# Latent weight products on groups of 32 rows, and a later first feed-forward weight, in a perceiver layer kernel

## The chip, the cores and the metric

The kernel runs on one core of a Trainium2 chip. The metric is the time of one execution on the device in microseconds, lower is better.

## The reference

The input x holds 16 batches of 64 rows by 512 features, the context ctx_1024 16 batches of 1601 rows by 512. Three sub-layers follow one another, each on the normalised x and each added to x:

```
x = x + xattn(_layernorm(x), ctx)     # q = x Wq^T + bq; k, v = ctx Wk^T + bk, ctx Wv^T + bv; softmax(q k^T / sqrt(512)) v
x = x + attn(_layernorm(x))           # 16 heads of 32, causal, each head's q, k, v passed through 32x32 latent weights
    qkv = x @ c_attn_w.T + c_attn_b;  q_lat = q @ q2l_w.T + q2l_b;  k_lat, v_lat = k, v @ kv2l_w.T + kv2l_b
    rope(q_lat), rope(k_lat);  q_for_k = q_lat @ wqk_w.T + wqk_b;  y = softmax(q_for_k k_lat^T / sqrt(32)) v_lat
    y = (y @ l2o_w.T + l2o_b) @ cproj_w.T + cproj_b
x = x + ffn(_layernorm(x))            # bitlinear 512 -> 2048, gelu, bitlinear 2048 -> 512
bitlinear(x, W, b): w_scale = mean|W|; Wq = round(W / w_scale) clipped to -1..1, times w_scale;
                    x rounded to 8 bits by its row's maximum; xq @ Wq.T + b
```

## The kernel before

The 16 batches are worked in 8 pairs (2 x 64 = 128 rows). The main loop of each engine runs over iterations i = 0 to 7. Iteration i does the cross attention of pair i; from i = 1 on the self attention of pair k = i - 1; from i = 2 on the feed-forward of pair j = i - 2. A tail after the loop finishes the last pairs. Each engine's list of instructions is written by hand, engines wait for one another by semaphores (`wait_ge`), and each engine works strictly down its list. TensorE (PE) makes the products, VectorE (DVE) and ScalarE (ACT) copy out of PSUM and do the softmax and quantisation, GpSimd (POOL) some small steps, and the SyncE queue (SP) issues nearly all loads, also in one fixed order.

Cross attention of a pair: the context comes twice, as keys (four chunks of about 400 rows, each loaded as two halves of 0.82 MB into `key_ring`, four slots) and as values (13 tiles t = 0 to 12 of 0.52 MB, the last one of 80 rows, into `val_ring`, six slots). A key half's slot comes free when `score` has used it (semaphore s_half), a value's when `values` has (pv). `score(i, c)` multiplies chunk c (line 392), `probs` turns the exponentials (line 412), `values(i, first, end)` multiplies value tiles (line 405), `turn_x`, `query` and `project` stand at the end of the iteration.

Work that is done once, in iterations 0 and 1, is what the change touches:

- Latent units. The self attention's three 512 x 512 weights are multiplied by the 32 x 32 latent weights. `bd_raw` holds these as a 128 x 128 matrix with four copies on its diagonal. `lat_units` (line 577) makes 12 units u; unit u = 4r + m is four matmuls of 128 x 128 x 128, and fills one PSUM bank, which ACT (even u) or DVE (odd u) copies to `wlat_t`. The trace has two records for each such float32 matmul.
- Feed-forward weights. W1 comes in four blocks of 1.05 MB through four stages: `w2_raw` (stage 3), `b1_row` (2) and the two halves of `f_arena` (0 and 1). Their absolute values are summed (`abs_part` on ACT, `abs_rows` on DVE), PE adds the sums over the rows (`weight_mean`), DVE makes the scale (`weight_scale`), and `ternary(n, block, stage, loads)` turns one stage into -1, 0, 1 with two DVE instructions (lines 1247 and 1248) and counts the semaphore tern up. W2 then takes the same four stages: its load of block n waits for tern >= n + 1.

```
for n, (part, stage) in enumerate(((3, 3), (2, 2), (0, 0), (1, 1))):
    sp.wait_ge(sem("tern"), n + 1)
    load_weight(w2_in, part, stage)

for i in range(1, NP):
    load_keys(i, 2)
    load_keys(i, 3)
    if i == 1:
        load_vals(1, 0, VSLOTS)
```

These lines are SP's, and stand in both kernels: keys of pair 1's chunks 2 and 3 are issued behind all four W2 blocks. Before, W1's four loads stand ahead of pair 0's chunks 2 and 3; all four ternary blocks of W1 are made in iteration 0, in the order 3, 2, 0, 1.

Names in the views: `in_w` is W1 or W2, `w_raw` is w1_raw or w2_raw, `b_row` one of the row buffers, `in_ca` the three attention weights (into arena_a, k_bd and w1_raw), `in_cp` the output projection. At the end of iteration 1 PE runs `turn_x(2)`, then `a_probs(0)`, which waits for DVE's `att_norm` (lines 1184 and 1185).

## Time and profile before

| | |
|---|---|
| median of 3 runs | 556.2 us (554.13 to 557.58) |
| profiled execution, its time | 557.04 us |
| its span | 555.1 us |
| PE busy | 529.8 us (95%) |
| DVE busy | 347.8 us (63%) |
| ACT busy | 174.7 us (31%) |
| data moved | 128.18 MB, mean 231 GB/s |
| PE's idle time for values / keys / ACT's x1n_t | 10.3 / 1.8 / 1.9 us |

The span is what the trace covers, 1.9 us less than the execution's own time. Busy shares are means over the whole span; the first quarter of it differs from the rest in what the loads do, so it has to be read by stretches.

### The profile page before, as it was taken

To read this page: it belongs to the slowest core of one execution; us is meant where nothing else is said; L and a number is where in the kernel's file an instruction comes from. 1 tells how busy PE (TensorE), PEld (TensorE's weight loads), DVE (VectorE), ACT (ScalarE), POOL (GpSimd) and SP (SyncE) were. 2 spreads that over 40 slices of the span, in tenths; PEclk is the share of its full clock that TensorE was granted. 3 is DMA by queue.
4 is the path that set the end of the run, shared out by engine and by line. 5 is a ranking of instruction groups with operands and counts; after the bars stand their busy time and mean duration, and the time that the engine had idled before them with its cause. 6 is when DMAs were issued, how large, how long until landed. Compare 5 with 4: busy or idle time off the path is not lost.

```text
span 555.1 us, 8734 instructions
## 1 busy us (share of the span) xinstructions
PE 529.8 (95%) x3474; PEld 272.3 (49%) x3474; DVE 347.8 (63%) x712; ACT 174.7 (31%) x420; POOL 40.0 (7%) x49
## 2 busy tenths in 40 slices
PE   9999998979999999999999999999999999989976
PEld 5765253516444644536453644555453644444544
DVE  5346972985796267744795169735784269528786
ACT  0142115231245212440344114431253114521444
POOL 0000110000100011000200011001100011001010
PEclk9999999989999999999999999999999999999999
DMA  7999999996657835783666655692667560420001
GB/s 301 418 416 409 341 421 415 414 341 249 238 181 262 311 106 195 254 300 140 249 241 233 269 178 178 246 349 82 216 236 275 223 226 12 171 83 0 22 0 39
DMA packets 30761, 128.18 MB, mean 231 GB/s; under 512 B 3969, under 2 KB 4609, under 8 KB 29057
## 3 DMA queue, kind: packets, MB, share of 16 engines
q1 hardware_dynamic: 29280, 126.40, 61.0%
q10 hardware_dynamic: 1440, 1.22, 0.7%
q8 instruction: 28, 0.46, 0.3%
q14 instruction: 13, 0.10, 0.0%
HBM read 125.51 MB, written 2.10 MB: 230 GB/s over the span
## 4 chain that ended last, share of the span: by engine, by line
PE 71%; DMA 14%; DVE 12%; SPq 1%; ACT 1%; issue 1%; POOL 0%; DVEq 0%; ACTq 0%
PE psum L361 24%; PE psum L392 11%; PE psum L405 10%; DMA val_ring<-in_vals 8%; PE psum L356 5%; PE psum L509 4%; PE psum L565 4%; DVE small L1086 3%; DMA b_row<-in_w 3%; PE psum L604 3%; DMA key_ring<-in_keys 2%; PE psum L412 2%; DVE f_arena L1098 2%; PE psum L558 2%; DVE f_arena L1099 2%; PE psum L521 1%
## 5 line engine op out<-in xcount | busy, mean ns | idle before, releaser
L405 PE MATMUL psum<-val_ring,p_t 128*64 128x512 f32 (+1 forms) x416 | 99.2, 611 | 10.4 <-DMA val_ring<-in_vals 10.3
L392 PE MATMUL psum<-key_ring,qk_t 128*64 128x400 f32 (+1 forms) x512 | 92.9, 505 | 1.8 <-DMA key_ring<-in_keys 1.8
L405 PEld LDWEIGHTS psum<-val_ring,p_t 128*64 128x64 f32 (+1 forms) x416 | 26.8, 138 | 73.2 <-issue 44.0
L392 PEld LDWEIGHTS psum<-key_ring,qk_t 128*64 128x64 f32 x512 | 34.2, 136 | 52.9 <-issue 50.1
L361 PE MATMUL psum<-wlat_t,x1n_t 128*128 128x512 f32 x128 | 57.7, 596 | 2.0 <-ACT x1n_t L814 1.9
L872 ACT ACTIVATE arena_a<-arena_a,small 128x64 f32<-128x64 f32 x112 | 37.2, 333 | 33.9 <-DVE small L1157 33.9
L307 POOL TENSOR_TENSOR small<-small 128x1 f32<-128x1 f32 x24 | 17.6, 733 | 418.5 <-DVE small L1016 418.5
L361 PE MATMUL psum<-w_raw,f_arena 128*128 128x512 fp8e4 x192 | 43.6, 380 | 0.0
L361 PEld LDWEIGHTS psum<-wlat_t,x1n_t 128*128 128x128 f32 x128 | 23.7, 190 | 27.5 <-issue 24.5
L814 ACT ACTIVATE x1n_t<-psum 128x512 f32<-128x512 f32 x15 | 8.9, 596 | 73.6 <-PE psum L356 73.6
L361 PEld LDWEIGHTS psum<-w_raw,f_arena 128*128 128x128 bf16 x192 | 18.3, 98 | 27.2 <-issue 7.5
L361 PE MATMUL psum<-xn_t,wqk_fold 128*128 128x128 f32 x256 | 29.9, 275 | 0.0
L361 PEld LDWEIGHTS psum<-xn_t,wqk_fold 128*128 128x128 f32 x256 | 29.3, 192 | 0.5 <-issue 0.5
L361 PE MATMUL psum<-wv_t,scores 128*128 128x512 f32 x64 | 29.5, 604 | 0.0
L509 PE MATMUL psum<-wlat_t,x1n_t 128*64 128x256 f32 x256 | 29.3, 380 | 0.0
L565 PE MATMUL psum<-wout_t,qf_t 128*128 128x512 f32 x64 | 28.8, 592 | 0.0
L850 ACT ACTIVATE f_arena<-f_arena 128x512 f32<-128x512 f32 x24 | 15.1, 631 | 42.6 <-DVE f_arena L1079 42.6
L1114 DVE TENSOR_TENSOR arena_a<-psum,blat_row 128x512 f32<-128x512 f32 x16 | 11.0, 688 | 24.8 <-PE psum L361 24.8
L1387 DVE TENSOR_TENSOR x<-psum,xb 128x512 f32<-128x512 f32 x8 | 5.5, 692 | 31.1 <-PE psum L361 31.1
L1198 DVE TENSOR_SCALAR_CACHE_REDUCE scores<-psum 128x400 f32<-128x400 f32 (+1 forms) x32 | 18.3, 571 | 10.4 <-PE psum L392 10.4
L814 ACT ACTIVATE f_arena<-psum 128x1024 bf16<-128x1024 bf16 (+1 forms) x15 | 14.3, 991 | 32.7 <-PE psum L451 32.7
L356 PE MATMUL psum<-ident,arena_a 128*128 128x128 f32 x160 | 22.7, 279 | 1.2 <-ACT arena_a L878 0.8
(216 smaller groups left out, 737.1 us busy)
## 6 DMA issues: line engine op xcount, KB each, us to landing
val_ring<-in_vals SPq DMA_DIRECT2D x96, 512.0 KB, 6.3
key_ring<-in_keys SPq DMA_DIRECT2D x48, 800.0 KB, 6.9
key_ring<-in_keys SPq DMA_DIRECT2D x16, 802.0 KB, 6.3
f_arena<-in_w SPq DMA_DIRECT2D x4, 1024.0 KB, 17.0
val_ring<-in_vals SPq DMA_DIRECT2D x8, 320.0 KB, 5.0
f_arena<-in_fold SPq DMA_DIRECT2D x4, 512.0 KB, 5.3
x_in<-in_x SPq DMA_DIRECT2D x8, 256.0 KB, 2.5
w_raw<-in_w SPq DMA_DIRECT2D x2, 1024.0 KB, 19.1
```

The costliest lines, as they stand in the source:

```text
L307: nc.gpsimd.tensor_tensor(col(ln_cols[n] + 9), col(ln_cols[n] + 8), col(half), ALU.pow).then_inc(sem(f"ln{n}_rstd"), 1)
L356: mm = nc.tensor.transpose(bank[:, m * P:(m + 1) * P], src(m), ident[:, :])
L361: mm = nc.tensor.matmul(bank, lhs(n), rhs(n), start=(n == 0), stop=(n == k - 1))
L392: mm = nc.tensor.matmul(bank[b * T:(b + 1) * T, 0:KEYS[c]], qk_t[:, 2 * h + kk, b * T:(b + 1) * T], key_unit(c, h)[:, kk, b, :], start=(h ...
L405: mm = nc.tensor.matmul(banks[0][b * T:(b + 1) * T, :], p_t[0:r, t, b * T:(b + 1) * T], val_ring[0:r, n % VSLOTS, b, :], start=(t == 0), s ...
L509: mm = nc.tensor.matmul(to, x1n_t[:, m, b * T:(b + 1) * T], w[:, :, e, :], start=(m == 0), stop=(m == KC - 1))
L565: mm = nc.tensor.matmul(bank, ya_t[:, m, :], wout_t[:, m, :], start=(m == 0), stop=(m == KC - 1))
L604: mm = nc.tensor.matmul(banks[m], fold_raw[:, k, 0, m * P:(m + 1) * P], fold_raw[:, k, 1, :], start=(k == 0), stop=(k == KC - 1))
L814: return nc.scalar.activation(to, at, ACT.Copy)
L872: done = nc.scalar.activation(att[:, h, :], att[:, h, :], ACT.Exp, bias=col(a_neg + h), accum_out=col(a_sum + h))
L1086: last = vec.tensor_reduce(f.col(h_max + n), f.hidden[:, n * D:(n + 1) * D], AX_X, ALU.max, apply_absolute_value=True)
L1198: vec.tensor_scalar(scores[:, KOFF[c]:KOFF[c] + KEYS[c]], banks[c % 2][:, 0:KEYS[c]], 1.0, None, ALU.mult, ALU.max, accum_out=col(m_grp + ...
```

## The change

1. `lat_units(r)` makes the units of one weight r together, from matmuls of 32 rows: each of the old matmuls becomes four, one for each group g of 32 rows, with 32 columns moving instead of 128. Group g writes into bank g of the four, so all four units of an r are finished together, and the copies to `wlat_t` write runs of 32 elements (`lat_dst`, `lat_src`). The number of matmuls goes from 48 to 192.
2. SP's order: pair 0's first six values now stand ahead of its key chunks 2 and 3, and W1's four blocks behind these keys and `in_cp`. In iteration 1 the values 6 to 12 of pair 1 stand ahead of pair 2's key chunks 0 and 1.
3. DVE: ternary blocks 0 and 1 of W1 move from iteration 0 to iteration 1, the first behind `score_out(1, 1)`, the second behind `latent_out(0, 1)`. The two `abs_rows` go to the second half of iteration 0, and the scale of W2 from ahead of `score_out(1, 2)` to behind `probs_out(1, 3)`.
4. ACT: the sums of W1 go behind pair 0's `probs_out`, and all eight of W2 behind `xt_out`, which they stood half ahead of.
5. PE: `weight_mean(0)` goes between the values 9 and 10 of pair 0, `weight_mean(1)` behind `probs(1, 3)`.

SP's queue where W2's blocks and pair 1's keys are issued, in the kernel before (in_w2 is W2, in_vals the values, each with the buffer it goes to):

```order
L218 DMA key_ring<-in_keys 128x1600 [waits s_half] x2
L236 DMA w2_raw<-in_w2 128x2048 [waits tern]
L236 DMA b1_row<-in_w2 128x2048 [waits tern]
L236 DMA f_arena<-in_w2 128x2048 [waits tern] x2
L218 DMA key_ring<-in_keys 128x1600 [waits s_half] x4
L227 DMA val_ring<-in_vals 128x1024 [waits pv] x6
L233 DMA x_in<-in_x 128x512 [waits xb,xn]
L218 DMA key_ring<-in_keys 128x1604 [waits s_half] x2
L218 DMA key_ring<-in_keys 128x1600 [waits s_half] x2
L227 DMA val_ring<-in_vals 128x1024 [waits pv] x6
L227 DMA val_ring<-in_vals 80x1024 [waits pv]
```

The same place in the changed kernel:

```order
L222 DMA key_ring<-in_keys 128x1600 [waits s_half] x2
L240 DMA w2_raw<-in_w2 128x2048 [waits tern]
L240 DMA b1_row<-in_w2 128x2048 [waits tern]
L240 DMA f_arena<-in_w2 128x2048 [waits tern] x2
L222 DMA key_ring<-in_keys 128x1600 [waits s_half] x4
L231 DMA val_ring<-in_vals 128x1024 [waits pv] x6
L237 DMA x_in<-in_x 128x512 [waits xb,xn]
L231 DMA val_ring<-in_vals 128x1024 [waits pv] x6
L231 DMA val_ring<-in_vals 80x1024 [waits pv]
L222 DMA key_ring<-in_keys 128x1604 [waits s_half] x2
L222 DMA key_ring<-in_keys 128x1600 [waits s_half] x2
```

Only the seven values and the four key halves of pair 2 have changed places in this stretch; the W2 blocks wait for tern as before, with pair 1's key halves (x4) behind them.

DVE at the start of iteration 1, before: from the second score chunk to the third.

```order
L1198 TENSOR_SCALAR scores,small<-psum 128x400 [waits s_half]
L1114 TENSOR_TENSOR arena_a<-psum,blat_row 128x512 [waits a_q]
L1114 TENSOR_TENSOR arena_a<-psum,blat_row 128x512 [waits a_k]
L1236 TENSOR_REDUCE small<-psum 128x1 [waits w_sum]
L1237 TENSOR_SCALAR small<-small 128x1 [waits dve_step]
L1238 TENSOR_SCALAR small<-small 128x1 [waits dve_step]
L1239 TENSOR_SCALAR small<-small 128x1
L1240 TENSOR_SCALAR small<-small 128x1
L1198 TENSOR_SCALAR scores,small<-psum 128x400 [waits s_half,w_mean]
```

And in the changed kernel:

```order
L1213 TENSOR_SCALAR scores,small<-psum 128x400 [waits s_half]
L1262 TENSOR_SCALAR w1_raw<-f_arena,small 128x2048 [waits stage_hid]
L1263 SCALAR_TENSOR_TENSOR w1_raw<-f_arena,small,w1_raw 128x2048 [waits dve_step]
L1129 TENSOR_TENSOR arena_a<-psum,blat_row 128x512 [waits a_q]
L1129 TENSOR_TENSOR arena_a<-psum,blat_row 128x512 [waits a_k]
L1262 TENSOR_SCALAR w1_raw<-f_arena,small 128x2048 [waits stage_bf]
L1263 SCALAR_TENSOR_TENSOR w1_raw<-f_arena,small,w1_raw 128x2048 [waits dve_step]
L1213 TENSOR_SCALAR scores,small<-psum 128x400 [waits s_half]
```

The two ternary blocks (rows with w1_raw) now stand ahead of and behind the two `latent_out` (blat_row), and the five steps of W2's scale are gone from here.

The diff, cut to these places:

```diff
@@ -169,8 +169,12 @@
             at = (c % 2 * 2 + h) * 4 * KEYS[0]
             return key_ring[:, at:at + 4 * KEYS[c]].rearrange("p (k b s) -> p k b s", k=2, b=PAIR)
 
-        def lat_dst(n):
-            return wlat_t[:, n % KC, (n // KC) * D:(n // KC + 1) * D]
+        def lat_dst(u):
+            r, g = divmod(u, GH)
+            return wlat_t[:, :, r * D:(r + 1) * D].rearrange("p m (c g l) -> p g m c l", g=GH, l=HD)[:, g, :, :, :]
+
+        def lat_src(u):
+            return unit_bank(u).rearrange("p (m c l) -> p m c l", m=KC, c=KC)
 
         N_LAT, N_OUT = 3 * KC, KC
         BOUT = N_LAT + N_OUT
@@ -242,19 +246,19 @@
             load_keys(0, 1)
             for r in range(3):
                 sp.dma_start(ca_raw[r], ca_in[r]).then_inc(sem(f"ca_in{r}"), 16)
+            load_vals(0, 0, 6)
+            load_keys(0, 2)
+            load_keys(0, 3)
+            sp.wait_ge(sem("unit"), KC)
+            sp.dma_start(cp_t, cp_in).then_inc(sem("cp_in"), 16)
             load_weight(w1_in, 3, 3)
             load_weight(w1_in, 2, 2)
             sp.wait_ge(sem("fold"), KC)
             sp.wait_ge(sem("accs"), 2)
             load_weight(w1_in, 0, 0)
             load_weight(w1_in, 1, 1)
-            load_keys(0, 2)
-            load_keys(0, 3)
-            sp.wait_ge(sem("unit"), KC)
-            sp.dma_start(cp_t, cp_in).then_inc(sem("cp_in"), 16)
-            load_vals(0, 0, VSLOTS)
             load_x(1)
-            load_vals(0, VSLOTS, NT)
+            load_vals(0, 6, NT)
             sp.dma_start(wv_t[:, :, :], wv_in).then_inc(sem("wv_in"), 16)
             load_keys(1, 0)
             load_keys(1, 1)
@@ -270,9 +274,13 @@
                     load_vals(1, 0, VSLOTS)
                 if i + 1 < NP:
                     load_x(i + 1)
+                if i == 1:
+                    load_vals(i, VSLOTS, NT)
+                if i + 1 < NP:
                     load_keys(i + 1, 0)
                     load_keys(i + 1, 1)
-                load_vals(i, VSLOTS, NT)
+                if i > 1:
+                    load_vals(i, VSLOTS, NT)
                 if j is not None:
                     sp.wait_ge(sem("res"), j + 1)
                     sp.dma_start(out_pairs[j], x2s[j % NX][:, :]).then_inc(sem(f"stored{j % NX}"), 16)
@@ -566,17 +574,22 @@
                 if end == KC:
                     mm.then_inc(sem("a_o"), 1)
 
-            def lat_units(first, end):
-                for u in range(first, end):
-                    r, m = divmod(u, KC)
-                    if m == 0:
-                        pe.wait_ge(sem(f"ca_in{r}"), 16)
-                    if u >= 6:
-                        wait_unit(pe, u - 6)
+            def lat_units(r):
+
+                pe.wait_ge(sem(f"ca_in{r}"), 16)
+                if r > 0:
+                    for u in range(4 * r - 6, 4 * r - 2):
+                        if u >= 0:
+                            wait_unit(pe, u)
+                for m in range(KC):
                     for c in range(KC):
-                        mm = nc.tensor.matmul(unit_bank(u)[:, c * P:(c + 1) * P], ca_raw[r][:, c, m * P:(m + 1) * P],
-                                              bd_raw[:, min(r, 1), :], start=True, stop=True)
-                    mm.then_inc(sem("unit"), 1)
+                        for g in range(GH):
+                            rows = slice(g * HD, (g + 1) * HD)
+                            at = (m * KC + c) * HD
+                            mm = nc.tensor.matmul(unit_bank(GH * r + g)[:, at:at + HD], ca_raw[r][rows, c, m * P:(m + 1) * P],
+                                                  bd_raw[rows, min(r, 1), rows], start=True, stop=True)
+                            if m * KC + c == KC * KC - 1:
+                                mm.then_inc(sem("unit"), 1)
 
             def out_units():
                 pe.wait_ge(sem("cp_in"), 16)
...
@@ -654,9 +668,6 @@
                         f_hidden(j, n)
                 if k is not None:
                     a_latent(k, 1, banks[7])
-                if i == 1:
-                    pe.wait_ge(sem("qk"), 2)
-                    weight_mean(1, banks[5])
                 score(i, 2)
                 if j is not None:
                     pe.wait_ge(sem("fh_out"), 4 * j + 4)
@@ -664,14 +675,10 @@
                     f_turn_hidden(j, 1, banks[4])
                 score(i, 3)
                 if i == 0:
-                    lat_units(2 * KC, N_LAT)
-                    pe.wait_ge(sem("s_out"), 4)
-                    weight_mean(0, banks[1])
+                    lat_units(2)
                 if k is not None:
                     pe.wait_ge(sem("k_out"), k + 1)
                     a_values(k, banks[7])
-                    if i == 1:
-                        pe.wait_ge(sem("w_mean"), 2)
                     a_turn(k, "a_qt", q_lat, banks[5])
                     pe.wait_ge(sem("q_out"), k + 1)
                     a_turn(k, "a_kt", k_lat, banks[6])
@@ -698,6 +705,9 @@
                 else:
                     wait_unit(pe, 6 + 3)
                 probs(i, 3)
+                if i == 1:
+                    pe.wait_ge(sem("s_out"), 4 * i + 4)
+                    weight_mean(1, banks[1])
                 if k is not None:
                     pe.wait_ge(sem("kt_out"), k + 1)
                     a_query(k, banks[6])
...
@@ -715,7 +727,10 @@
                 if j is not None and i < NP - 1:
                     pe.wait_ge(sem("pt_dve"), 2 * i + 2)
                     f_out(j, banks[5])
-                values(i, 6 if i == 0 else 5, NT)
+                if i == 0:
+                    values(i, 6, 10)
+                    weight_mean(0, banks[1])
+                values(i, 10 if i == 0 else 5, NT)
                 if i == 0:
                     wait_unit(pe, BOUT - 2)
                     wait_unit(pe, BOUT - 1)
...
@@ -906,15 +925,8 @@
             for i in range(NP):
                 k, j = stages_of(i)
                 if i == 0:
-                    for which, stage in enumerate((3, 2)):
-                        for part in range(2):
-                            abs_part(0, which, part, stage, 1)
                     for u in range(0, 2 * KC, 2):
                         unit_out(u)
-                if i == 1:
-                    for which, stage in ((0, 3), (1, 2)):
-                        for part in range(2):
-                            abs_part(1, which, part, stage, 2)
                 if k is not None:
                     xt_out(k, banks[7])
                 if j is not None:
@@ -922,7 +934,7 @@
                     hq_out(j, 0, banks[3])
                     hq_out(j, 1, banks[4])
                 if i == 1:
-                    for which, stage in ((2, 0), (3, 1)):
+                    for which, stage in enumerate((3, 2, 0, 1)):
                         for part in range(2):
                             abs_part(1, which, part, stage, 2)
                 act.wait_ge(sem("c_bias"), i + 1)
@@ -939,6 +951,9 @@
                 probs_out(i, 2)
                 if i == 0:
                     load(bout_row[:, :], row("cpb"), "bout_in")
+                    for which, stage in enumerate((3, 2)):
+                        for part in range(2):
+                            abs_part(0, which, part, stage, 1)
                     for u in range(N_LAT, BOUT):
                         unit_out(u)
                 if k is not None:
...
@@ -1304,11 +1319,12 @@
                     score_out(i, 1)
                     for u in range(1, 2 * KC, 2):
                         unit_out(u)
-                    abs_rows(2, 0)
                 if j is not None:
                     xq_out(j, banks[2])
                 if i > 0:
                     score_out(i, 1)
+                if i == 1:
+                    ternary(0, 0, 0, 1)
                 if k is not None:
                     latent_out(k, 0)
                 if j is not None:
@@ -1319,14 +1335,12 @@
                 if k is not None:
                     latent_out(k, 1)
                 if i == 1:
-                    weight_scale(1, banks[5])
+                    ternary(0, 1, 1, 1)
                 score_out(i, 2)
                 if k is not None:
                     if k == 0:
                         dve.wait_ge(sem("consts_in"), 32)
                     rotate(k, 0)
-                if i == 0:
-                    abs_rows(3, 1).then_inc(sem("abs_dve"), 1)
                 score_out(i, 3)
                 row_max(i)
                 if k is not None:
@@ -1338,6 +1352,8 @@
                     unit_out(11)
                 probs_out(i, 1)
                 probs_out(i, 3)
+                if i == 1:
+                    weight_scale(1, banks[1])
                 dve.wait_ge(sem("exp"), i + 1)
                 vec.reciprocal(col(e_rec), col(e_sum)).then_inc(sem("c_rec"), 1)
                 if i == 1:
@@ -1349,17 +1365,17 @@
                 if 0 < i < NP - 1:
                     norm_x(i + 1)
                 if i == 0:
-                    weight_scale(0, banks[1])
                     dve.wait_ge(sem("cp_in"), 16)
                     dve.wait_ge(sem("cols"), 1)
                     step(vec.tensor_tensor(cp_acc, cp_t[:, 0, :], cp_t[:, 1, :], ALU.add))
                     step(vec.tensor_tensor(cp_acc, cp_acc, cp_t[:, 2, :], ALU.add))
                     vec.tensor_tensor(cp_acc, cp_acc, cp_t[:, 3, :], ALU.add).then_inc(sem("cp_acc"), 1)
+                    abs_rows(2, 0)
+                    abs_rows(3, 1).then_inc(sem("abs_dve"), 1)
+                    norm_x(1)
                     dve.wait_ge(sem("unit"), N_LAT)
+                    weight_scale(0, banks[1])
                     ternary(0, 3, 3, 1)
-                    ternary(0, 2, 2, 1)
-                    norm_x(1)
-                    ternary(0, 0, 0, 1)
                 if i == 1:
                     ternary(1, 0, 0, 2)
                 if j is not None and i < NP - 1:
@@ -1372,7 +1388,7 @@
                 if k is not None:
                     att_out(k, banks[6])
                 if i == 0:
-                    ternary(0, 1, 1, 1)
+                    ternary(0, 2, 2, 1)
                 if i == 1:
                     ternary(1, 1, 1, 2)
                 if i + 1 < NP:
```

## Rows read from the trace of the kernel before

**Rows 1.** The page's sections 1 and 2: engines' busy time; GB/s in 40 slices.

```profile
PE 529.8 (95%) x3474; PEld 272.3 (49%) x3474; DVE 347.8 (63%) x712; ACT 174.7 (31%) x420; POOL 40.0 (7%) x49
...
GB/s 301 418 416 409 341 421 415 414 341 249 238 181 262 311 106 195 254 300 140 249 241 233 269 178 178 246 349 82 216 236 275 223 226 12 171 83 0 22 0 39
```

**Rows 2.** Stretches: length, busy time and instructions of each engine, PEclk, DMA share, GB/s.

```profile
110.00:120.00 10.00, 7.70 (x28) 2.03 (x26) 9.09 (x13) 3.62 (x22) 1.11 (x2) 0.83 1.03 391
...
130.00:140.00 10.00, 10.00 (x65) 5.51 (x65) 5.53 (x9) 0.60 (x1) 0.93 (x1) 1.00 0.39 138
...
116.00:120.00 4.00, 3.80 (x12) 1.12 (x12) 3.20 (x6) 3.62 (x22) 1.11 (x2) 0.57 1.04 368
```

**Rows 3.** PE's timeline in iteration 0: start us, us, instructions, [idle before].

```profile
32.58 3.84 PE L577 MATMUL psum<-v_bd,arena_a 128*128 128x128 f32 x32
36.26 3.74 PE L577 MATMUL psum<-v_bd,k_bd 128*128 128x128 f32 x32
40.75 1.56 PE L392 MATMUL psum<-key_ring,qk_t 128*64 128x400 f32 x8 [0.76 <-DMA key_ring<-in_keys]
...
48.02 3.84 PE L577 MATMUL psum<-v_bd,w_raw 128*128 128x128 f32 x32
...
67.92 2.29 PE L405 MATMUL psum<-val_ring,p_t 128*64 128x512 f32 x8 [1.09 <-DMA val_ring<-in_vals]
```

**Rows 4.** PE's timeline in iteration 1, same columns.

```profile
84.57 0.66 PE L356 MATMUL psum<-ident,arena_a 128*128 128x128 f32 x4
87.10 7.13 PE L361 MATMUL psum<-wlat_t,x1n_t 128*128 128x512 f32 x16 [1.88 <-ACT x1n_t L814]
...
94.29 5.59 PE L392 MATMUL psum<-key_ring,qk_t 128*64 128x400 f32 x32
...
106.61 1.94 PE L405 MATMUL psum<-val_ring,p_t 128*64 128x512 f32 x8
...
115.08 1.08 PE L405 MATMUL psum<-val_ring,p_t 128*64 128x512 f32 x4 [2.10 <-DMA val_ring<-in_vals]
...
126.34 1.04 PE L356 MATMUL psum<-ident,arena_a 128*128 128x128 f32 x8
```

**Rows 5.** SyncE's timeline in iteration 1: start us, us spent issuing, loads.

```profile
70.23 4.72 SPq L236 DMA_DIRECT2D f_arena<-in_w  x2
80.64 4.36 SPq L218 DMA_DIRECT2D key_ring<-in_keys  x4
```

**Rows 6.** VectorE's timeline: ternary block, latent_out, weight_scale's first and last, probs_out, att_norm.

```profile
70.93 1.28 DVE L1247 TENSOR_SCALAR w_raw<-f_arena,small 128x2048 fp8e4<-128x2048 f32 x1
72.24 2.35 DVE L1248 SCALAR_TENSOR_TENSOR w_raw<-f_arena,small,w_raw 128x2048 fp8e4<-128x2048 f32 x1
...
94.28 0.69 DVE L1114 TENSOR_TENSOR arena_a<-psum,blat_row 128x512 f32<-128x512 f32 x1 [2.74 <-PE psum L361]
94.88 0.15 DVE L1236 TENSOR_REDUCE small<-psum 128x1 f32<-128x8 f32 x1
...
95.39 0.14 DVE L1240 TENSOR_SCALAR small<-small 128x1 f32<-128x1 f32 x1
...
105.41 0.87 DVE L195 COPY p_t<-psum 128x512 f32<-128x512 f32 x2
...
122.59 1.22 DVE L1185 TENSOR_TENSOR arena_a<-arena_a,small 128x1024 f32<-128x1024 f32 x1
```

**Rows 7.** From issue to landing: line 239's first loads, then pair 0's last value.

```profile
DMA to landing us min/median/max: 3.7/5.3/7.6
...
DMA to landing us min/median/max: 5.6/5.6/5.6
```

**Rows 8.** PE's groups, form by form: records, busy us and mean ns.

```profile
L531 PE MATMUL psum<-k_bd,qf_t 32*64 32x64 f32 x512 | 7.3, 230 | 0.0
...
L612 PE MATMUL psum<-ones,qf_t 128*128 128x1 f32 x8 | 1.0, 240 | 0.0
```

**Rows 9.** The page's section 5: ACT's copies to x1n_t.

```profile
L814 ACT ACTIVATE x1n_t<-psum 128x512 f32<-128x512 f32 x15 | 8.9, 596 | 73.6 <-PE psum L356 73.6
```

17 lines of the change are left out of this document (12 added, 5 removed).

## The prediction

> **What bounds the kernel now.** The page's busy shares come first: PE 95%, DVE 63% [rows 1]. PE is the bound over the whole, so normally only PE work or PE waits count. The GB/s by slices changes that for the beginning: from slice 2 to slice 8 (14 to 111 us) the loads run at 409 to 421, except 341 in slice 5, and never reach that again [rows 1]. The stretches agree: from 110 to 120 us the DMA share is 1.03, from 130 to 140 it is 0.39 [rows 2]. So until the end of iteration 1 (126 us) PE runs behind a full pipe of loads, and after it PE runs by itself. PE's waits show the same: in iteration 0 it waits for key halves of chunks 2 and 3 and for a value [rows 3], in iteration 1 for ACT's x1n_t (1.88 us) and for values (2.10 us at 115.08) [rows 4]. Everything that the change does lies before 137 us. The question is therefore by how much the start of `a_probs` in iteration 1, at 126.34 us before [rows 4], shifts; behind it the program is the same and PE-bound, so I carry that shift to the end.
>
> **Iteration 0: little to gain.** The same bytes are loaded before pair 0's last value as before; only their order changes. Ahead of key chunk 2 stand 3.15 MB of values instead of 4.2 MB of W1, 1.05 MB less; at 415 GB/s (the mean of slices 2 to 4 in rows 1) that is 2.5 us, so the first half, waited for until 40.75 us [rows 3], lands at about 38.2. But W1 now stands ahead of values 6 to 12, and the last of these decide the end of the iteration: before, PE waits until 67.92 us for value 11 [rows 3], and value 12, issued at 63.4 us behind its ring slot, takes 5.6 us [rows 7] to 69.0. With PE earlier at value 6 the slot of value 12 is free earlier, the pipe in front of it is as full. I take 1.0 us of gain, bounds 0 and 2.5.
>
> **The units.** Before, 48 matmuls take 3.84 + 3.74 + 3.84 us [rows 3], about 11.3. Now 192 matmuls, 384 records, each with 32 rows, 128 stationary columns and 32 moving ones, the four groups in turn. No row shows this form. The nearest with 32 rows and changing groups is line 531: 512 records in 7.3 us, 14 ns each [rows 8], which gives 5.5 us; but its stationary operand has 64 columns. The nearest for 128 columns with next to nothing moving is line 612, 8 records in 1.0 us, the last of them 0.24 long, so (1.0 - 0.24) / 7 = 109 ns from one to the next [rows 8]: four groups side by side would give 384 x 109 / 4 = 10.5 us, none side by side 42 us. If the two records of one instruction wait for each other and the next group for both, two are under way at a time, and it is 21 us. I take 10.5, nearer to line 531 in form and to line 612 in columns. The 0.8 us gained on PE are worth nothing by themselves: PE is waiting for loads here anyhow, 1.8 us in all for key halves and 1.09 us for a value [rows 3]. The Trainium skill, TensorEngine Tiling (Array Packing), section Instruction Overhead, says of trn2 that a matmul with one column moving has the latency of one with 60, and advises against taking the tiling factor from a dimension that is already small. Here the moving dimension shrinks from 128 to 32; that rule would put at least 60 cycles, 25 ns at 2.4 GHz, on each record, 9.6 us for 384 without overlap. Line 531's 14 ns per record [rows 8] already lie below such a floor, so the trace bears it out only for matmuls that don't overlap.
>
> **Iteration 1, ACT.** The transposes that end at 84.57 + 0.66 = 85.23 us are followed by a copy of 0.6 us [rows 9], but PE waits until 87.10 [rows 4], since ACT is still summing W2. With the sums behind it the wait is about 0.65 us: 1.2 us gained. `a_latent(0, 1)` then ends at 87.10 + 7.13 - 1.0 - 1.2 = 92.0 us (94.2 before).
>
> **The new wait.** This is the term that decides. SP issues pair 1's key chunks 2 and 3 behind W2's last block, which waits for the fourth ternary block. Before, that block ends at 72.24 + 2.35 = 74.6 us [rows 6], and the key halves are issued from 80.64 us [rows 5], 13.6 us before `score(1, 2)` starts at 94.29 [rows 4]. Now the fourth block stands behind the second `latent_out`, which can't start before `a_latent(0, 1)` ends. DVE: 92.0 + 0.6 (latent_out, 0.69 less the overlap with the next) + 3.7 (70.93 to 74.59 [rows 6]) = 96.3 us. Queued behind SP's wait are one W2 block, the four key halves, pair 1's first six values, x, and the other seven. The loads issued until then have landed, so the pipe starts empty. An empty pipe's first load of 0.52 MB needs 3.7 us [rows 7], that is 1.26 us of transfer and 2.4 of latency. W2's block and a key half, 1.05 + 0.82 MB, take 2.4 + 4.5 us: first key half at 103.3. PE stands from 92.0 to 103.3, 11.3 us. The other three halves come 2.0 us apart, at 109.2, and the last fourth of `score` (5.59 / 4) ends at 110.6 us. PE's clock may fall in the wait: behind the 2.10 us wait of before the four microseconds from 116 were granted 0.57 of the full 2.4 GHz on average, mostly 1.2 GHz [rows 2]; here the halves come slower than PE works at full speed, so this costs at most 1 us. I take 111.0, against 94.29 + 5.59 = 99.9 before: +11.1 us.
>
> **What is given back, and what ends last.** Two paths lead from there to `a_probs`.
> PE's path: values start 6.7 us later as before (106.61 - 99.88), at 117.7. They took 19.7 us up to `a_probs`, waits included [rows 4]. Now pair 2's key halves, 3.28 MB or 7.9 us of loads, are out of their way. Without waits 13 values take 0.93 each (1.94 for two, overlap taken off) and the scores between them 0.9 [rows 8]: 13.0, and 0.5 for `turn_x`. The last value's load can't be issued before value 6 is done, and lands 5.6 us later [rows 7], 1.2 us too late. Sum 14.7, so 132.4: 5.0 us of the 11.1 are given back.
> DVE's path: from the end of `score(1, 3)` DVE works with hardly a gap through the rotation, the copies (105.41), two ternary blocks of W2, the mask and maximum, the next pair's norm and a third ternary block to the end of `att_norm` at 122.59 + 1.22 = 123.8 us [rows 6], 23.9 us behind 99.9. It was 2.5 us ahead of `a_probs`. The scale of W2, moved into this path, adds 0.65 us to it (94.88 to 95.39 + 0.14 before [rows 6]). None of it is given back: 111.0 + 23.9 + 0.65 = 135.6 us. DVE ends last, and PE waits 3.2 us for it. Shift of `a_probs`: 135.6 - 126.3 = +9.3 us.
> The clock: behind that second wait a fall like that at 116 us [rows 2] would cost (1 - 0.57) x 4 = 1.7 us of PE-bound work. One follows waits of 1.2 and 3.2 us here, one of 2.10 before; I take 1.0 of 0 to 1.7.
> Sum: +10.3. The profiled execution would go from 557.0 to 567.3 us. It is 0.8 above the median of the runs; on the median 556.2 the change gives 566.5.
>
> **The rivals.**
> (a) DVE does not end last, because it had more play than I see. Then PE's path holds, +6.1: 562.3 us. For it speaks that some DVE waits of before lie inside the 23.9; against it, that the blocks stand back to back there.
> (b) Faster: the keys come in time. This is the same spot with the other outcome: if the fourth ternary block ended by 85 us (11 us before my estimate), the 7.9 us of key loads taken out of the values' way would count in full, PE's path would end 7 us earlier, and DVE's path, 2.2 us earlier and 0.65 longer, would decide at 97.7 + 23.9 + 0.65 = 122.2, a shift of -4.1: 552.1 us. For it speak the saturated loads and the 2.10 us wait; against it, that the block stands behind a product of PE that ends at 92.0.
> (c) The row groups don't overlap: 21 us (or 42) in place of 11.3 is 9.7 (31) more PE work in iteration 0, where 2.9 us of waits can take some: +6.8 (28) on top, 573 us (594).
> (d) The stall is shorter, since several loads in flight share the engines and the first key half doesn't wait for all of W2's block: up to 2.5 us less, and with (a) +3.6: 559.8 us, close to no change.
>
> **Chances and range.** My forecast 0.60, (a) 0.14, (b) 0.07, (c) 0.10, (d) 0.09. The range 559 to 573 takes in (a), (d) and the forecast with its bounds (gain in iteration 0 of 0 to 2.5, clock 0 to 1.7, latency), and leaves out (b) and most of (c). One per cent, about what a measurement of this kernel can tell from no change, is 5.6 us: slower than 561.8 is 0.81 (the forecast, (c), most of (a)), within 0.12, faster 0.07.
>
> **What the profile after would show.** PE idle some 11 us ahead of the third score chunk of iteration 1, ended by a key load; SP issuing W2's last block at about 96 us and GB/s dropping ahead of it; value waits of iteration 1 down to about 1 us; PE waiting some 3 us for DVE's att_norm at 132 to 136 us; and units that take about 10.5 us in all. I am wrong if the third ternary block or the fourth ends much before 92 us, if the keys land within 4 us of their issue, or if the 20 us after iteration 1 hold play that takes the shift back.

## The result and the profile after

The changed kernel takes 574.83 us (median of 4 runs, 574.38 to 575.25) against 555.55 for the kernel before (4 runs, 554.13 to 557.58), a ratio of 1.033 with an interval of 1.029 to 1.038. The profiled execution went from 557.04 to 574.69 us, +17.65, where +10.3 was forecast; that time lies above the whole range of 559 to 573.

The page of the changed kernel, sections 1 and 2, beside [rows 1]:

```profile
PE 539.8 (94%) x3762; PEld 279.7 (49%) x3762; DVE 347.2 (61%) x712; ACT 174.8 (31%) x420; POOL 40.0 (7%) x49
...
PEclk9977999699999999999999999999999999999989
...
GB/s 309 413 414 364 249 403 133 272 308 350 395 236 244 235 248 228 173 257 304 126 191 253 327 99 213 233 300 180 231 246 223 262 191 40 147 98 0 21 1 37
```

Two things are new. PE is busy 10 us longer, though its waits were what the change was expected to alter, and the clock row has 7s in the third and fourth slice (29 to 57 us) and a 6 in the eighth (100 to 115 us, where PE stands for 11 us). And the pipe of loads, full before, has two holes: the fifth slice (249) and the seventh (133). A kernel whose PE busy time grows by 10 us for the same products has either dearer instructions or a lower clock; here it is the clock. PE's timeline of iteration 0, to be laid beside [rows 3] (start, us, instructions, wait before it):

```profile
32.93 4.34 PE L589 MATMUL psum<-v_bd,arena_a 32*128 32x32 f32 x128
38.23 7.05 PE L589 MATMUL psum<-v_bd,k_bd 32*128 32x32 f32 x128 [0.96 <-DVE wlat_t L1240]
45.21 7.75 PE L400 MATMUL psum<-key_ring,qk_t 128*64 128x400 f32 x32
52.89 3.87 PE L589 MATMUL psum<-v_bd,w_raw 32*128 32x32 f32 x128
56.70 3.03 PE L420 MATMUL psum<-ident,scores 128*128 128x128 f32 x13
...
75.85 0.66 PE L364 MATMUL psum<-ident,xn 128*128 128x128 f32 x4
```

The same set of 64 matmuls takes 4.34, 7.05 and 3.87 us, and the score chunks and transposes behind them are long too (7.75 and 3.03 us, against 5.59 and 1.62 for the same instructions at full clock in the kernel before). `turn_x` starts at 75.85 us. Before, it started at 70.14. The stretches of PE alone (length, busy time and records, granted clock, DMA share, GB/s) show what lengthens them:

```profile
34.00:36.00 2.00, 2.00 (x81) 0.99 1.02 418
36.00:38.00 2.00, 1.27 (x28) 0.50 1.03 418
...
48.00:50.00 2.00, 2.00 (x10) 0.60 1.03 426
...
56.00:58.00 2.00, 2.00 (x30) 0.61 0.08 29
58.00:60.00 2.00, 2.00 (x11) 0.54 0.00 0
```

TensorE is granted 0.50, that is 1.2 of 2.4 GHz, from 36.0 to about 49.6 us and again from about 56.4 to 59.8 us. The finer stretches show that it isn't a wait that brings it down:

```profile
35.00:35.50 0.50, 0.50 (x28) 1.00 1.02 421
35.50:36.00 0.50, 0.50 (x26) 0.95 1.04 426
36.00:36.50 0.50, 0.50 (x20) 0.50 1.00 410
```

At 36.0 us PE has been at work without a gap since before 32.93, 3 us of it on the new 32-row matmuls, and the 0.96 us wait for DVE comes only at 37.3. In the last two rows of the longer stretches the DMA engines stand still as well (0.08 and 0.00). SyncE's timeline says why: the values' ring is full, and its next place comes free when PE has used value 0, which it starts on at 59.66 us. The same view shows the queue of iteration 1, as in [rows 5]:

```profile
60.85 9.27 SPq L231 DMA_DIRECT2D val_ring<-in_vals  x7
...
95.27 8.83 SPq L240 DMA_DIRECT2D f_arena<-in_w  x2
104.15 2.14 SPq L222 DMA_DIRECT2D key_ring<-in_keys  x4
```

PE in iteration 1, to be laid beside [rows 4]:

```profile
92.31 7.13 PE L369 MATMUL psum<-wlat_t,x1n_t 128*128 128x512 f32 x16 [0.69 <-ACT x1n_t L829]
110.61 7.48 PE L400 MATMUL psum<-key_ring,qk_t 128*64 128x400 f32 x32 [11.17 <-DMA key_ring<-in_keys]
...
125.00 1.94 PE L413 MATMUL psum<-val_ring,p_t 128*64 128x512 f32 x8
...
135.05 1.08 PE L413 MATMUL psum<-val_ring,p_t 128*64 128x512 f32 x4 [1.11 <-DMA val_ring<-in_vals]
...
142.74 1.06 PE L364 MATMUL psum<-ident,arena_a 128*128 128x128 f32 x8 [1.30 <-DVE arena_a L1200]
```

And DVE there, to be laid beside [rows 6]: the second `latent_out`, the fourth ternary block and `att_norm`.

```profile
99.48 0.69 DVE L1129 TENSOR_TENSOR arena_a<-psum,blat_row 128x512 f32<-128x512 f32 x1 [2.74 <-PE psum L369]
100.08 1.28 DVE L1262 TENSOR_SCALAR w_raw<-f_arena,small 128x2048 fp8e4<-128x2048 f32 x1
101.40 2.35 DVE L1263 SCALAR_TENSOR_TENSOR w_raw<-f_arena,small,w_raw 128x2048 fp8e4<-128x2048 f32 x1
...
141.37 1.23 DVE L1200 TENSOR_TENSOR arena_a<-arena_a,small 128x1024 f32<-128x1024 f32 x1
```

The chain of the stall reads off these rows: `a_latent(0, 1)` ends at 99.4, the block behind `latent_out` at 103.75, SyncE issues W2's last block and the keys at 104, PE starts on the first half 6.5 us later and has stood for 11.17 us. SyncE's waits for the third and fourth ternary block (W2's third block is issued from 95.27 us, the fourth at 104) are the second hole in the loads. `a_probs` starts at 142.74 against 126.34, +16.4 us of the +17.65. Near the end of the kernel there is one more difference:

```profile
553.07 0.40 PE L443 MATMUL psum<-ident_b,key_ring 128*128 128x128 bf16 x4 [2.67 <-DVE key_ring L1083]
554.25 5.30 PE L369 MATMUL psum<-w_raw,key_ring 128*128 128x512 fp8e4 x16
```

Before, the same wait (2.66 us) was followed by the same product in 3.61 us at the full clock; here the clock is at 0.50 from 556 to 558 and it takes 5.30. That is +1.7, and -0.4 stays for everything else.

### The profile page after: what moved, and what is told of

Same layout as the page of the kernel before. It is cut to its first block, busy times and chain, and to the rows that moved or that the text cites. A ratio compares the mean times of both kernels' runs of the same rounds, so it can differ in the third digit from the quotient of the medians.

```text
span 572.7 us, 9312 instructions
## 1 busy us (share of the span) xinstructions
PE 539.8 (94%) x3762; PEld 279.7 (49%) x3762; DVE 347.2 (61%) x712; ACT 174.8 (31%) x420; POOL 40.0 (7%) x49
## 4 chain that ended last, share of the span: by engine, by line
PE 75%; DVE 16%; DMA 6%; issue 1%; ACT 0%; POOL 0%; DVEq 0%; SPq 0%; POOLq 0%
PE psum L369 24%; PE psum L400 14%; PE psum L413 9%; DMA val_ring<-in_vals 5%; PE psum L364 4%; PE psum L517 4%; PE psum L573 4%; DVE small L1101 3%; PE psum L589 3%; PE psum L617 2%; PE psum L420 2%; DVE f_arena L1113 2%; PE psum L566 1%; DVE f_arena L1114 1%; DVE w_raw L1263 1%
## 5 line engine op out<-in xcount | busy, mean ns | idle before, releaser
L400 PE MATMUL psum<-key_ring,qk_t 128*64 128x400 f32 (+1 forms) x512 | 96.3, 522 | 11.2 <-DMA key_ring<-in_keys 11.2
L413 PE MATMUL psum<-val_ring,p_t 128*64 128x512 f32 (+1 forms) x416 | 97.6, 602 | 7.4 <-DMA val_ring<-in_vals 7.3
L400 PEld LDWEIGHTS psum<-key_ring,qk_t 128*64 128x64 f32 x512 | 35.7, 141 | 64.7 <-issue 63.2
L369 PEld LDWEIGHTS psum<-wlat_t,x1n_t 128*128 128x128 f32 x128 | 23.7, 190 | 26.3 <-issue 24.5
L364 PEld LDWEIGHTS psum<-ident,arena_a 128*128 128x128 f32 x160 | 17.3, 141 | 13.2 <-issue 13.2
```

The costliest lines, as they stand in the source:

```text
L364: mm = nc.tensor.transpose(bank[:, m * P:(m + 1) * P], src(m), ident[:, :])
L369: mm = nc.tensor.matmul(bank, lhs(n), rhs(n), start=(n == 0), stop=(n == k - 1))
L400: mm = nc.tensor.matmul(bank[b * T:(b + 1) * T, 0:KEYS[c]], qk_t[:, 2 * h + kk, b * T:(b + 1) * T], key_unit(c, h)[:, kk, b, :], start=(h ...
L413: mm = nc.tensor.matmul(banks[0][b * T:(b + 1) * T, :], p_t[0:r, t, b * T:(b + 1) * T], val_ring[0:r, n % VSLOTS, b, :], start=(t == 0), s ...
```

## The experiments

All are compared with runs of the kernel before made in between on the same chip: median 556.99 us (13 runs) for full rows, row groups alone and the two with keys first; 556.94 (17) for thin matmuls, group by group, two groups and two moves; 556.31 (23) for ballast, block earlier, all three and values first. The number to look at in the profile is the start of `a_probs`, 126.34 before and 142.74 after.

**Units back on 128 rows, the rest changed.**

```diff
-lat_units(0)
-lat_units(1)
+lat_units(0, 2 * KC)
...
-lat_units(2)
+lat_units(2 * KC, N_LAT)
```

> The changed kernel with the twelve latent units made by 48 matmuls of 128 rows again; load order and places of the ternary blocks stay changed. Theory A (the 32-row matmuls bring TensorE's clock down in iteration 0, and that is what the forecast missed): granted clock 1.00 from 30 to 60 us, values of pair 0 end at 69 to 71 us in place of 75.9, key stall in iteration 1 still 10 to 12 us, time 565 to 568. Rival B (pair 0's first values take the ring early, the pipe of loads runs dry at 55 us and that delays iteration 0): the gap in the loads before 61 us and the end of pair 0's values stay within 2 us of the changed kernel's, time 572 to 575.

569.95 us (568.48 to 571.06), ratio 1.023 (1.019 to 1.028). PE's timeline at the units, and one stretch of its clock:

```profile
33.63 3.84 PE L581 MATMUL psum<-v_bd,arena_a 128*128 128x128 f32 x32
37.31 3.74 PE L581 MATMUL psum<-v_bd,k_bd 128*128 128x128 f32 x32
...
46.50 3.84 PE L581 MATMUL psum<-v_bd,w_raw 128*128 128x128 f32 x32
```

```profile
36.00:38.00 2.00, 2.00 (x21) 1.00 1.01 416
```

And PE behind the key wait:

```profile
103.65 8.24 PE L396 MATMUL psum<-key_ring,qk_t 128*64 128x400 f32 x32 [11.21 <-DMA key_ring<-in_keys]
```

The clock stays at 1.00 up to the key wait. `turn_x` starts at 69.54, 0.6 us earlier than before the change; the loads go on at 402 and 412 GB/s from 56 to 60 us; the key wait is 11.21 us; `a_probs` starts at 136.54, +10.2. So all that the diff does apart from the row groups costs about what the forecast had for the whole (+9.3 at this point), and the row groups cost 142.74 - 136.54 = 6.2 us. Its time is above the 565 to 568 that was expected; the drop near the end of the kernel is here as well (5.30 us for the same product) and makes 1.7 us of that.

**Row groups alone, on the kernel before:** its queues and order, with the new `lat_units`, `lat_dst` and `lat_src`.

```diff
-lat_units(2 * KC, N_LAT)
+lat_units(2)
```

> The kernel before with the 32-row units alone; load order and ternary blocks as before. Theory A: the clock falls to 1.2 GHz within a few us of the first 32-row matmuls here too, the units take 14 us or more in place of 11.3, pair 0's values end 3 to 6 us later; part of it is given back by value waits of iteration 1, time 557 to 561. Rival B (the load order is needed for the delay): clock stays at 1.00, time 554 to 556.5.

565.75 us (564.20 to 568.80), ratio 1.017 (1.011 to 1.022). PE's timeline, the second set and `turn_x`:

```profile
38.30 7.05 PE L585 MATMUL psum<-v_bd,k_bd 32*128 32x32 f32 x128 [0.96 <-DVE wlat_t L1239]
...
76.70 0.66 PE L360 MATMUL psum<-ident,xn 128*128 128x128 f32 x4
```

The three sets take 4.19, 7.05 and 3.77 us, the clock is 0.50 from about 36.3 to 50.0 us and again from 56.8 to 60.3, the DMA share is 0.00 from 58 to 60 here too, `turn_x` starts 6.6 us later than before, and `a_probs` at 132.21: +5.9. At this point the cost of the row groups is about the same with the old queue order as with the new. The time is a miss, though: 557 to 561 was expected, and the median is 8.8 us above the kernel before, not 5.9. The profiled execution, at 568.80 the slowest of the four, lost the rest behind 490 us, where its clock is 0.86 and 0.80 in the stretches 490 to 500 and 500 to 510 and falls again behind 540; why it falls there is not shown. The first of the two holes in the loads therefore belongs to the clock, and not to the moved loads.

**Thin but full height; and 32 rows, group by group.** Two kernels ask which property of the units brings the clock down. In the first each matmul keeps its 32 moving columns but uses all 128 rows; in the second the 32-row matmuls are issued one group after the other, so that neighbours share a row group.

```diff
-mm = nc.tensor.matmul(unit_bank(GH * r + g)[:, at:at + HD], ca_raw[r][rows, c, m * P:(m + 1) * P],
-                      bd_raw[rows, min(r, 1), rows], start=True, stop=True)
+mm = nc.tensor.matmul(unit_bank(GH * r + g)[:, at:at + HD], ca_raw[r][:, c, m * P:(m + 1) * P],
+                      bd_raw[:, min(r, 1), rows], start=True, stop=True)
```

```diff
-for m in range(KC):
-    for c in range(KC):
-        for g in range(GH):
+for g in range(GH):
+    for m in range(KC):
+        for c in range(KC):
```

> The changed kernel with the same 192 unit matmuls of 32 moving columns, but each over all 128 rows (the other rows of the latent matrix are zero, so the products are the same). No two can run side by side. Theory A1 (what brings the clock down is that only 32 rows work at a time): granted clock stays 1.00 through the units, although each weight r takes longer, 128 records at about 100 ns, 13 us. Rival A2 (what brings it down is that only 32 columns move per weight load, whatever the height): clock falls in the units here too, and a weight takes 20 us or more from there on.

> The changed kernel with the 32-row unit matmuls sorted by row group: all 16 of group 0, then group 1, and so on, so that neighbours never lie in different groups but at three places. If groups really overlap in the changed kernel (33 ns per record there at full clock), a weight r takes 100 ns per record here, 13 us at full clock, more when the clock falls; if the 33 ns come from the low height and not from overlap, 4.3 us as in the changed kernel.

One run each, 634.20 and 631.70 us. The first set of each in PE's timeline, full height first, and the clock of each:

```profile
33.72 24.16 PE L589 MATMUL psum<-v_bd,arena_a 128*128 128x32 f32 x128
```

```profile
34.00:36.00 2.00, 2.00 (x21) 1.00 1.05 429
36.00:38.00 2.00, 2.00 (x18) 0.86 0.99 410
38.00:52.00 14.00, 14.00 (x68) 0.50 0.32 129
```

```profile
33.66 21.75 PE L589 MATMUL psum<-v_bd,arena_a 32*128 32x32 f32 x128
```

```profile
34.00:36.00 2.00, 2.00 (x20) 1.00 1.03 419
...
38.00:40.00 2.00, 2.00 (x11) 0.50 1.02 419
```

Both have 20 to 21 records in 2 us at the full clock, 100 ns from one to the next, and fall to 0.50 during the first set (at about 37.4 and 37.3 us), PE working without a gap. They stay there for the rest of the set, 14 us and more of work without a gap. Low height isn't needed for the fall, nor is the overlap of groups; of the two theories for the full height, the one that puts it on the 32 moving columns holds. And the overlap in the changed kernel is real: 92 records in the 2.5 us from 33.0 to 35.5, 27 ns each, where the same matmuls in group order need 100.

**Two groups of 64 rows, 64 columns moving.**

```diff
-for g in range(GH):
-    rows = slice(g * HD, (g + 1) * HD)
...
+for h in range(2):
+    rows = slice(2 * h * HD, 2 * (h + 1) * HD)
...
```

> The changed kernel with the units made on two groups of 64 rows with 64 moving columns: 96 matmuls. Both theories of the clock lie between: if the clock falls by how little of the array works, this has twice the work per record of the 32-row form, and the fall comes later or not at all; a weight r takes 64 records at about 55 ns, 3.5 us, at full clock. If it stays at 1.00 iteration 0 ends at 69 to 71 us as with 128 rows; if it falls as in the changed kernel, at 74 to 76.

One run, 574.38 us. PE's timeline and stretches:

```profile
37.30 6.28 PE L590 MATMUL psum<-v_bd,k_bd 64*128 64x64 f32 x64 [0.91 <-DVE wlat_t L1242]
```

```profile
36.00:38.00 2.00, 1.09 (x21) 1.00 1.01 415
38.00:40.00 2.00, 2.00 (x26) 0.56 1.02 419
...
56.00:60.00 4.00, 3.77 (x22) 1.00 0.47 105
```

The fall comes 2 us later (38 us), and doesn't come a second time behind the third set. Here it stands behind the 0.91 us wait for DVE, so that this run doesn't tell what 64 columns would do without a wait. `turn_x` starts at 72.62, in between 69.54 and 75.85; a key wait of 11.41 us follows. At the full clock a set takes 3.79 us here, 3.84 or 3.74 with 128 rows, 3.77 to 3.87 with 32. At the full clock neither form of splitting gains anything over 128 rows; what differs is the clock.

**One plain matmul of 128 rows and 128 moving columns ahead of every 16 unit matmuls** (their product is overwritten and not used).

```diff
-    for u in range(4 * r - 6, 4 * r - 2):
+    for u in range(4 * r - 6, 4 * r):
...
 for m in range(KC):
+    keep_warm(1, banks[(6, 5, 3)[r]][:, 0:P])
     for c in range(KC):
```

> The changed kernel with twelve more matmuls of 128 x 128 x 128 (identity by identity, the product is not used), one ahead of each 16 unit matmuls of 32 rows; 2.8 us more work at full clock. Theory A2 (the clock falls since the thin matmuls keep little of TensorE at work per us): with about a quarter of the time spent in full matmuls the fall comes later or not at all, and if it does not come iteration 0 ends 2 to 4 us earlier than in the changed kernel in spite of the added work. Rival F (the fall has another cause at that place, such as the wait between two weights): clock at 0.50 from 36 us as before.

One run, 584.76 us. Stretches of PE:

```profile
36.00:38.00 2.00, 2.00 (x61) 1.00 1.03 422
38.00:40.00 2.00, 0.42 (x17) 0.65 1.01 405
```

The clock now outlives the first set, but falls in the wait behind it, 1.58 us long in this kernel since all four copies of the first set must be done instead of two, for the bank that the plain matmul writes. It is still down at 54 us, and `turn_x` starts at 84.95. In the third set it falls once more, at 62.5 us, with PE at work without a gap, so the ballast didn't hold the clock there either. It delayed the first fall by 2.7 us, and iteration 0 ends 9.1 us later than in the changed kernel. Not all of that is the clock: each plain matmul adds some 0.4 us at the full clock (0.49 us recorded), about 5 us for twelve, where 2.8 were expected.

**Pair 1's keys ahead of the last two blocks of W2**, with the row groups and without.

```diff
 for n, (part, stage) in enumerate(((3, 3), (2, 2), (0, 0), (1, 1))):
+    if n == 2:
+        load_keys(1, 2)
+        load_keys(1, 3)
     sp.wait_ge(sem("tern"), n + 1)
     load_weight(w2_in, part, stage)
...
-    load_keys(i, 2)
-    load_keys(i, 3)
+    if i > 1:
+        load_keys(i, 2)
+        load_keys(i, 3)
```

> The changed kernel with one edit in the load queue: pair 1's key chunks 2 and 3 are issued ahead of the last two blocks of the second feed-forward weight, so behind no ternary block of iteration 1. Theory A (the key stall costs what it lasts less what the value waits give back, and DVE's path to att_norm then ends last): the 11.2 us wait goes, a_probs of iteration 1 starts at 129 to 132 us in place of 142.7, time 560 to 565. Rival C (the loads are the bound there anyway, so the wait only moves to pair 1's values): value waits of 6 us or more, time 568 or more.

> The changed kernel with both edits: units on 128 rows and pair 1's keys ahead of the last two blocks of the second weight. If the two causes add up (theory A): the sum of the two gains, 551 to 555 us, at or below the kernel before, since ACT's earlier x1n_t and fewer value waits of iteration 1 are what is left. If they hide each other: above 558.

With the row groups: 567.53 us (565.11 to 569.73), ratio 1.019 (1.014 to 1.024), `a_probs` at 135.06. Without them: 562.01 us (557.37 to 563.82, 10 runs), ratio 1.007 (1.004 to 1.010), `a_probs` at 131.36. Both are above what was expected (560 to 565 and 551 to 555). In the totals the two gains nearly add up: the changed kernel is 19.3 us above the kernel before, 13.0 with full rows, 10.5 with keys first and 5.0 with both. The key wait is gone in both. At `a_probs` it is worth 7.7 us with the row groups and 5.2 without, and both are less than the 11.2 us of the wait. PE's timeline without the row groups, and ACT's:

```profile
68.44 3.67 PE L413 MATMUL psum<-val_ring,p_t 128*64 128x512 f32 x8 [1.12 <-DMA val_ring<-in_vals]
...
109.71 3.04 PE L420 MATMUL psum<-ident,scores 128*128 128x128 f32 x13 [2.18 <-ACT scores L931]
```

```profile
105.66 1.06 ACT L852 ACTIVATE x_odd<-f_arena 128x1024 bf16<-128x1024 f32 x1 [3.90 <-DMA f_arena<-in_w]
...
107.95 1.61 ACT L931 ACTIVATE scores<-scores,small 128x1601 f32<-128x1601 f32 x1
```

W2's last block has a second customer. ACT sums it ahead of pair 1's exp, so the exp can't start before the block has come; PE waits 2.18 us for the scores, and works at half clock behind that. The first row is a clock drop behind value waits in iteration 0, 3.67 us for two values in place of some 2.0. It moves `turn_x` to 72.04, 2.5 us later than with full rows alone, and the half clock goes on behind it: the next large product (line 369, `wqk_fold`) starts 4.1 us later (75.42 against 71.33). The two programs are the same up to that point, so the drop doesn't come from the edit. The ten runs reach from 557.37 to 563.82 us at mean granted clocks of 0.987 to 0.994, and the profiled one, 563.30 at 0.988, is among the slowest. The drop is likely why 5.2 and not 7.7 us came of the edit here, as both are read from one execution each; how much of it the value waits behind took up is not shown.

**The fourth ternary block directly behind the third**, ahead of both `latent_out`; the rest changed.

```diff
 ternary(0, 0, 0, 1)
+ternary(0, 1, 1, 1)
 latent_out(k, 0)
 ...
 latent_out(k, 1)
-ternary(0, 1, 1, 1)
```

> The changed kernel with one DVE step moved: the fourth ternary block stands directly behind the third, ahead of the first latent_out, in place of behind the second. Theory A (the key wait is as long as that block is late): the block ends at 98.9 us in place of 103.7, PE's wait for keys 6.3 to 6.8 us in place of 11.2, a_probs of iteration 1 at 137.5 to 138.5 us in place of 142.7, time 569 to 571. Rival C (the loads already queued are the bound): wait above 9 us, time 573 or more.

570.81 us (570.37 to 572.05), ratio 1.026 (1.022 to 1.030). PE's timeline:

```profile
106.46 8.49 PE L400 MATMUL psum<-key_ring,qk_t 128*64 128x400 f32 x32 [6.26 <-DMA key_ring<-in_keys]
```

The block ends at 99.6 instead of 103.75, 4.15 us earlier, and PE starts on the keys 4.15 us earlier (106.46 instead of 110.61): the end of the stall follows the block. `a_probs` starts at 139.60, 3.1 us earlier (137.5 to 138.5 was expected); another 1.0 goes into the score chunk that is longer at half clock (8.49 against 7.48).

**All three: full rows, keys first, block earlier.**

> The changed kernel with units on 128 rows, pair 1's keys ahead of the last two blocks of the second weight, and the fourth ternary block directly behind the third. In the run with the first two of these ACT began the softmax exponential of pair 1 at 107.95 us only because it first summed W2's last block, which landed at 105.6. Theory D (that is what is left of the loss): the last block is issued some 5 us earlier, PE's 2.2 us wait for ACT's scores goes, and a_probs starts at 127 to 129 us in place of 131.4; time 555 to 560, equal to the kernel before. Rival E (the value loads of iteration 1 are the bound): a_probs at 130 or later, time as with the two edits, 561 to 563.

555.21 us (552.19 to 557.08, 10 runs), ratio 0.997 (0.994 to 0.999). PE's timeline:

```profile
102.67 1.64 PE L420 MATMUL psum<-ident,scores 128*128 128x128 f32 x13 [0.26 <-ACT scores L931]
...
122.94 1.06 PE L364 MATMUL psum<-ident,arena_a 128*128 128x128 f32 x8 [0.31 <-DVE arena_a L1190]
```

The wait for the exp is down to 0.26 us, and `a_probs` starts at 122.94, 3.4 us earlier than before the change and 19.8 earlier than with it. 127 to 129 was expected. That is the whole cost of the change at that point, undone with the units back on 128 rows, but without undoing the new places of W1 or taking the two ternary blocks out of iteration 1. What arrives in the total is less, in part because the product near the end of the kernel takes 4.60 us here instead of 3.61.

**Single moves on the kernel before.** First the values 6 to 12 of pair 1 ahead of pair 2's keys and ACT's copies ahead of its sums of W2; then the values alone.

```diff
+if i == 1:
+    load_vals(i, VSLOTS, NT)
 if i + 1 < NP:
     load_keys(i + 1, 0)
     load_keys(i + 1, 1)
-load_vals(i, VSLOTS, NT)
+if i > 1:
+    load_vals(i, VSLOTS, NT)
```

and, in the first of the two kernels only, for ACT:

```diff
-if i == 1:
-    for which, stage in ((0, 3), (1, 2)):
-        for part in range(2):
-            abs_part(1, which, part, stage, 2)
 if k is not None:
     xt_out(k, banks[7])
+if i == 1:
+    for which, stage in ((0, 3), (1, 2)):
+        for part in range(2):
+            abs_part(1, which, part, stage, 2)
```

> The kernel before with only the two parts of the change that gave something back: pair 1's values 6 to 12 issued ahead of pair 2's key chunks 0 and 1, and ACT's copy to x1n_t ahead of its sums of the second weight. Units, load order of iteration 0 and ternary blocks as before. Theory A: 1.2 us from the copy, and value waits of iteration 1 down from 6.6 us (half clock included) to about 1, of which DVE's path to att_norm lets 2.5 us through; a_probs starts at 122 to 123.5 us in place of 126.3, time 551.5 to 554 where the kernel before has 555 to 557. Rival (the loads are the bound, keys of pair 2 now come late): 555 or more.

> The kernel before with one move of the change alone: pair 1's values 6 to 12 issued ahead of pair 2's key chunks 0 and 1. ACT's order stays, so TensorE does not wait 2.65 us for the sum of W2 as in the run with both moves. Theory A: values of pair 1 wait 3 to 4 us instead of 6.6 and the clock does not fall there; a_probs starts at 123.8 to 124.5 us in place of 126.3, time 553 to 555.5 beside 556.9 for the kernel before. Rival: keys of pair 2, issued later, are late for iteration 2: 557 or more.

Both moves: 559.51 us (556.16 to 562.13, 12 runs), ratio 1.004 (1.001 to 1.006), a miss: 551.5 to 554 was expected. PE's wait for the copy did go from 1.88 to 0.69 us, but the sums, now later, are wanted by `weight_mean(1)` (the view names no releaser, the program has this wait there):

```profile
95.24 0.36 PE L600 MATMUL psum<-small,ones 128*128 128x8 f32 x2 [2.65 <-issue]
```

This costs part of the gain, but it isn't why the total is longer: `a_probs` starts at 125.22, 1.1 us earlier than before. The profiled execution loses 3 us behind that, in value waits of later iterations (4.6 us from 130 to 440 against 2.7) and in clock falls between 530 and 550 us (0.91 and 0.92). Whether the moves bring these about stays open.

Values alone: 554.32 us (553.54 to 558.29, 12 runs), ratio 0.997 (0.9947 to 0.9995), `a_probs` at 125.44, 0.9 earlier (123.8 to 124.5 was expected; a clock fall behind the 1.88 us wait for ACT, 8.83 us for a product that took 7.13 before, took some of it). This and the version with all three edits are the fastest, and stand 0.3% below the kernel before, with intervals that just leave out 1. That is too little to call either faster.

## Why the prediction was right in its direction and wrong in its size

**The step that failed is the term of the units, and with it "iteration 0: little to gain".** The units were costed at 10.5 us, from instruction durations at the full clock, as a gain of 0.8 worth nothing. At that clock the sets take about 3.8 us each (3.77 where a set ran wholly at it), 11.4 us in all and no less than before, so the gain of 0.8 wasn't there; the per-record estimate (109 ns over four groups side by side, 27 ns; measured 27) was right and the sum 0.9 us short. But they ran at 1.2 GHz for most of the second set and dragged the score chunk and the transposes along: 15.3 us for the units, 2.2 more for the chunk, 1.4 more for the transposes. About 1 us is not the clock's: all four units of a weight are now finished together, so PE waits 0.96 us for DVE's copy ahead of the second set, a wait that no version with 128 rows has and that the forecast didn't price. The values of pair 0 started at 59.66 us where they start at 51.69 with full rows; the value ring stayed full meanwhile and the loads paused; waits that PE has for values with full rows took up 1.7 of the 8.0 us. The term was +6.3 us at the end of iteration 0, not 0. Rival (c) had an extra cost at this place, but for another reason (groups that don't overlap), and so it couldn't lend the forecast a term of this size. I looked for clock falls behind waits only, since the one in [rows 2] stood behind one.

**Iteration 0 apart from that** was forecast at -1.0 with bounds 0 and -2.5; with full rows it is -0.6.

**Iteration 1, ACT:** about 0.65 us forecast, 0.69 measured. The 1.2 us gained were there, but half of it went to a wait of 0.47 us for DVE's `scores` in the norm between the pairs.

**The new wait** was the term that decides, and it is right: 11.3 forecast, 11.17 measured, with every part of it (block 4.3 us behind the product, key half 6.5 us after the issue). It stood at 99.4 to 110.6 instead of 92.0 to 103.3, as iteration 0 ended later. The earlier block showed that it is the block's end that sets it, the earlier keys that it is SyncE's order.

**What ends last** is right: DVE, and it works there with one wait of 0.73 us only, as before. From the end of `score(1, 3)` (118.1) to the end of `att_norm` (142.60) it took 24.5 us, where 23.9 + 0.65 was put. PE waited 1.30 us for it and not 3.2, because its own path was 1.9 us longer than put (to 141.4, 23.3 us behind `score(1, 3)`, instead of 21.4), 1.4 of it in value waits: 1.11 + 0.20 + 0.86 + 0.43 = 2.6 us instead of 1.2. Rival (a) is refuted by this, (d) by the 11.17 us.

**The clock** behind DVE's wait was put at 1.0 us; no fall came there (with the block earlier one did, behind a wait of 1.15 us). One came near the end of the kernel, 1.7 us, which was not in the sum.

So the sum as it was: 5.7 instead of -1.0 (6.7 us off), some 0.5 for the DVE wait between the pairs, -1.0 for the clock, +1.7 near the end, -0.4 for the rest: +7.5, where 17.65 - 10.3 = 7.35 were missing.

**What the experiments added to the account of the gain.** The forecast gave pair 1's keys one thing to wait for. There are two customers of W2's last block on this path, the key queue and ACT's sums; with the queue mended alone, ACT's is next, and only the version that also has the block earlier gets it all back (131.36 to 122.94, of which up to 4.1 is the clock drop of iteration 0 in the first). With full rows the rest of the forecast can be read by itself: PE stands from 92.4 to 103.65 us (92.0 to 103.3 forecast), the score chunk ends at 111.9 (111.0), and `a_probs` starts 24.65 us behind it (24.55). So the +10.2 against +9.3 at this point come term by term, but for PE's own path, which left 1.00 us to wait for DVE instead of 3.2.

What stays open is why some waits of 1 to 3 us are followed by a lower clock and others of the same length aren't: the same 2.7 us wait near the end was followed by none before, and by one in the changed kernel and in the version of all three edits; the same 1.9 us wait for ACT in iteration 1 by none before, and by one in two other kernels (8.83 us for the product instead of 7.13). The program alone doesn't decide it: over the runs of the kernel before the mean granted clock goes from 0.991 to 1.000. So the 1.7 us near the end may belong to the execution and not to the change. The falls of iteration 0 are another matter: the 7.05 us set stands in the trace of every version with four row groups side by side and no ballast, and the four runs of the changed kernel agree in their mean clock, 0.973 to 0.976.

## What to carry to other kernels

Cost a change of matmul shape at both levels of the clock: if matmuls with few moving columns fill a stretch, ask what happens to the heavier work behind them at half speed, and which queue stands still meanwhile. When a producer is moved behind a late product, list every reader of what it releases on every queue, not only the first; mending one of them shows the next. Before splitting a matmul over row groups, count the loads of stationary columns: with the same 128 in each group there are as many times more of them as there are groups, and here the split gained nothing.
